# The first queries squared ahead of the other tiles' turns, and the last norm taken tile by tile

**Profile.** The page is one execution under the profiler, slowest core; times in us unless marked ns, Lnnn a source line. Parts: engine busy times, 40 slices in busy tenths (PEclk is TensorE's granted clock), DMA queues, the critical chain, the costliest instruction groups (busy, mean ns, idle before and its releaser), DMA issues. The chain is left out here.

```text
span 677.3 us, 18329 instructions; the slowest of 8 cores (667.5 to 677.3 us)
## 1 busy us (share of the span) xinstructions
PE 579.2 (86%) x7375; PEld 330.1 (49%) x7395; DVE 491.6 (73%) x690; ACT 432.1 (64%) x933; POOL 241.5 (36%) x280
## 2 busy tenths in 40 slices
PE   3479999999999985589999988879999999989873
PEld 1312333334334332246666666546666666666562
DVE  4777577777777515778788886788888888888632
ACT  6403567676676774357787776757777777877543
POOL 4018265445351300343434432343243344333310
PEclk9955699999999996679999999999999999999985
DMA  4765061232100000011142113311233033110110
GB/s 116 184 138 108 25 133 32 72 81 63 32 25 10 1 1 0 4 29 33 34 126 72 33 34 86 97 48 33 67 105 84 23 122 90 27 29 9 34 32 9
DMA packets 30673, 38.68 MB, mean 57 GB/s; under 512 B 7134, under 2 KB 20860, under 8 KB 30588
## 3 DMA queue, kind: packets, MB, share of 16 engines
q1 hardware_dynamic: 26892, 35.40, 19.6%
q0 software_dynamic: 3120, 1.83, 2.1%
q10 hardware_dynamic: 576, 0.26, 0.2%
HBM read 24.70 MB, written 2.88 MB: 41 GB/s over the span
## 5 line engine op out<-in xcount | busy, mean ns | idle before, releaser
L855 ACT ACTIVATE arena<-bank 128x464 f32<-128x464 f32 (+3 forms) x256 | 121.7, 527 | 88.5 <-PE bank L1054 61.1
L1385 DVE TENSOR_REDUCE arena<-bank 128x1 f32<-128x1024 f32 (+3 forms) x128 | 138.2, 1120 | 41.6 <-PE bank L1037 31.0
L753 POOL TENSOR_TENSOR arena<-arena 128x1024 f32<-128x1024 f32 x41 | 96.7, 2359 | 88.5 <-DVE arena L1505 88.2
L1035 PE MATMUL bank<-arena 73*128 73x512 bf16 (+3 forms) x256 | 81.3, 404 | 14.3 <-DMA arena<-kx 7.6
L1130 PE MATMUL bank<-wqk,arena 128*128 128x512 f32 x164 | 85.1, 644 | 1.3 <-ACT arena L876 0.7
L1054 PE MATMUL bank<-arena 76*128 76x464 bf16 (+3 forms) x256 | 81.3, 364 | 1.5 <-ACT arena L855 1.5
L767 POOL TENSOR_TENSOR arena<-arena 128x1024 f32<-128x1024 f32 x20 | 38.1, 1906 | 118.1 <-DVE arena L1530 118.1
L1178 PE MATMUL bank<-ident,arena 128*128 128x128 f32 (+2 forms) x488 | 62.5, 272 | 19.8 <-DVE arena L1516 14.3
L1178 PEld LDWEIGHTS bank<-ident,arena 128*128 128x128 f32 (+2 forms) x488 | 50.6, 144 | 41.1 <-DVE arena L1516 18.7
L1516 DVE TENSOR_TENSOR arena<-arena 128x1024 f32<-128x1024 f32 x41 | 50.1, 1221 | 23.5 <-ACT arena L899 13.9
L1070 PE MATMUL bank<-arena 128*9 128x464 f32 (+3 forms) x512 | 64.6, 546 | 0.4 <-ACT arena L855 0.4
(11 more groups left out here) (158 smaller groups left out, 951.8 us busy)
## 6 DMA issues: line engine op xcount, KB each, us to landing
arena<-arena SPq DMA_DIRECT2D x150, 64.0 KB, 2.0
wqk<-in_L_ffn_Wqkv SPq DMA_DIRECT2D x12, 512.0 KB, 4.1
arena<-kx SPq DMA_DIRECT2D x48, 96.0 KB
wv<-in_L_ffn_Wqkv SPq DMA_DIRECT2D x6, 512.0 KB, 5.4
wo<-in_L_ffn_Wo SPq DMA_DIRECT2D x24, 128.0 KB, 3.0
w<-in_L_ffn_W SPq DMA_DIRECT2D x6, 341.0 KB, 3.3
kx<-table_room SPq DMA_DIRECT2D x4, 384.0 KB, 5.0
qx<-table_room SPq DMA_DIRECT2D x3, 384.0 KB, 3.8
```

Of the source, the lines that this page charges most:

```text
L753: gp.tensor_tensor(qkr[:, s], qkr[:, s], rots[:, s], ALU.add).then_inc(done, 1)
L855: act.activation(ring[:, n % 8, lo:TQ], bank[:, 4 + n % 3, lo:TQ], ACT.Exp, scale=SCALE1).then_inc(exp_done, 1)
L1035: last = mm(bank[:, b, 0:n], qst[0:MASKED, g, h, P * t:P * t + P], kst[0:MASKED, g, 2 * c + j, h, 0:n], start=True, stop=True)
L1385: ve.tensor_reduce(pmax[:, u % 2, t, c:c + 1], src, AX.X, ALU.max).then_inc(piece_read, 1)
```

**Timings so far.**

| what | value |
|---|---|
| time, median of 3 runs | 680.27 us (677.17 to 680.89) |
| profiled execution, its own time | 679.08 us |
| its span, slowest core (all cores) | 677.3 us (667.5 to 677.3) |
| TensorE matmul busy | 579.2 us (86%) |
| VectorE busy | 491.6 us (73%) |
| ScalarE busy | 432.1 us (64%) |
| GpSimd busy | 241.5 us (36%) |

**Computes.**

```python
x = x + layernorm(attention(layernorm(x)))            # 16 heads of 8, causal
y = layernorm(x)
for i in range(6):
    y = attn_layer(shift_tokens(y), ...) + y          # l2norm of q and k, rotary, window of 32
    y = ffn_layer(shift_tokens(y), ...) + y           # norm, a * gelu(gate) @ W2
x = x + layernorm(y)
```

**Patch.** At the entry, ScalarE takes all roots first (with only tile 0's copy between them), squares the first queries, and then copies the turned tiles 1 to 3. TensorE turns these tiles between the queries' and the keys' projection. VectorE's correction of one column at the edge of the own rows moves behind the first cosine product. At the exit, each own tile has its own turn, moments, root, sum and store; the steps of the first of the two are placed within the last pair's feed-forward (the `ahead` argument). The norm reads the turned tile from the bank and uses the two statistics instructions in place of the sums, the subtraction and the product.

```diff
-        def run(steps, places):
+        def run(steps, places, ahead=None):
             for _, _, k, step in sequence(places):
+                if ahead and k == NTILE - 1 and step in ahead:
+                    ahead[step]()
                 steps[step](k)
...
-            sp.wait_ge(all_done, 1)
-            sp.dma_start(out.rearrange("(t p) c -> p t c", p=P), z[:, FIRST:NQ, :]).then_inc(out_done, 16)
-            sp.wait_ge(out_done, 16)
+            for i in range(NQ - FIRST):
+                sp.wait_ge(all_done, i + 1)
+                sp.dma_start(out[P * i:P * i + P, :], z[:, FIRST + i, :]).then_inc(out_done, 16)
+            sp.wait_ge(out_done, 16 * (NQ - FIRST))
...
             for n, root in enumerate(ROOTS):
                 root_of(*root)
-                if n in (4, 6, 7):
-                    input_turned((4, 6, 7).index(n))
-            input_turned(3)
+                if n == 4:
+                    input_turned(0)
...
                                bank[:, 2 * s:2 * s + 2, :].rearrange("p b n -> p (b n)"), ACT.Square).then_inc(done, 1)
+                if (n, s) == (1, 0):
+                    for t in range(1, NQ):
+                        input_turned(t)
...
-            run(steps, ACT_AT)
-
-            act.wait_ge(last_ready, 1)
-            act.activation(x[:, FIRST:NQ, :]..., bank[:, 0:2, 64 * FIRST:64 * NQ]..., ACT.Copy).then_inc(last_read, 1)
-            own = slice(FIRST, NQ)
-            inverse_root(stat[:, 4, own], stat[:, 5, own], stat[:, 2, own], mean_square, LAST_ROOT, mean_log, scale_ready)
+            def last_root(i):
+                n, s = len(ROOTS) + i + 1, FIRST + i
+                act.wait_ge(mean_square, n)
+                act.activation(stat[:, 4, s:s + 1], moments[:, i, 0, 7:8], ACT.Ln, bias=eps_x[:, 0:1]).then_inc(mean_log, 1)
+                act.wait_ge(mean_log, n)
+                act.activation(stat[:, 2, s:s + 1], stat[:, 4, s:s + 1], ACT.Exp, scale=-0.5).then_inc(scale_ready, 1)
+
+            run(steps, ACT_AT, ahead={"norm": lambda: last_root(0)})
+            last_root(1)
...
                 project(k, 0, 1).then_inc(q_proj, 1)
+                if k == 0:
+                    for t in range(1, NQ):
+                        turn_input(t)
...
                 project(k, 1, 1).then_inc(k_proj, 1)
                 if k == 0:
-                    for t in range(1, NQ):
-                        turn_input(t)
                     pe.wait_ge(resid_ready, 2 * NQ)
...
-            pe.wait_ge(x_done, 2 * len(FEEDS))
-            for t in range(FIRST, NQ):
+            def turn_last(i):
+                t = FIRST + i
+                pe.wait_ge(x_done, 2 * fed(TILES.index((L - 1, t))))
                 for h in range(2):
                     r = 64 * h
-                    last = pe.transpose(bank[:, h, 64 * t:64 * t + 64], ...)
-            last.then_inc(last_ready, 1)
+                    last = pe.transpose(bank[:, 2 * i + h, 0:64], ...)
+                last.then_inc(last_ready, 1)
+
+            run(steps, PE_AT, ahead={"centre": lambda: turn_last(0)})
+            turn_last(1)
...
-            ve.wait_ge(resid_ready, 2 * FIRST)
-            edge = P * FIRST
-            ve.tensor_scalar(resid[64:P, edge:edge + 1], resid[64:P, edge:edge + 1], first[64:P, :], None, ALU.mult).then_inc(edge_ready, 1)
+            def fix_edge():
+                ve.wait_ge(resid_ready, 2 * FIRST)
+                edge = P * FIRST
+                ve.tensor_scalar(resid[64:P, edge:edge + 1], resid[64:P, edge:edge + 1], first[64:P, :], None, ALU.mult).then_inc(edge_ready, 1)
...
                 ve.tensor_tensor(qkr[:, s], projected(s), tab(l, t, s, 0).to_broadcast([P, H, DH]), ALU.mult).then_inc(done, 1)
+                if (n, s) == (1, 0):
+                    fix_edge()
...
-            run(steps, DVE_AT)
-            ve.wait_ge(last_read, 1)
-            own = slice(FIRST, NQ)
-            scale = norm(own, x[:, own, :], z[:, own], zsq[:, own], mean_square, scale_ready, LAST_ROOT)
-            step(ve.tensor_tensor(z[:, own], z[:, own], scale, ALU.mult))
-            ve.tensor_tensor(z[:, own], kept[:, own, :], z[:, own], ALU.add).then_inc(all_done, 1)
+            def last_moments(i):
+                ve.wait_ge(last_ready, i + 1)
+                m = moments[:, i, 0, :]
+                step(ve.bn_stats(m[:, 0:6], bank[:, 2 * i:2 * i + 2, 0:64]))
+                ve.bn_aggr(m[:, 6:8], m[:, 0:6]).then_inc(mean_square, 1)
+
+            def last_sum(i):
+                n, t = len(ROOTS) + i + 1, FIRST + i
+                ve.wait_ge(mean_square, n)
+                ve.wait_ge(scale_ready, n)
+                step(ve.tensor_scalar(z[:, t, :]..., bank[:, 2 * i:2 * i + 2, 0:64], moments[:, i, 0, 6:7], stat[:, 2, t:t + 1], ALU.subtract, ALU.mult))
+                ve.tensor_tensor(z[:, t, :], kept[:, t, :], z[:, t, :], ALU.add).then_inc(all_done, 1)
+
+            run(steps, DVE_AT, ahead={"gain": lambda: last_moments(0), "gated": lambda: last_sum(0)})
+            last_moments(1)
+            last_sum(1)
```

More of the change, by code:

```diff
@@ L207 @@
 ROOTS = [("z", 0), ("z", 1), ("x", 0), ("z", 2), ("x", 1), ("z", 3), ("x", 2), ("x", 3)]
-LAST_ROOT = len(ROOTS) + 1
 def schedule():
@@ L392, in build @@
         k_ss = sem("k_ss")
-        last_read = sem("last_read")
         last_ready = sem("last_ready")
@@ L781, in load_exp_ln @@
                 act.add_instruction(mybir.InstLoadActFuncSet(name=nc.get_next_instruction_name(), act_func_set_id=6))
[L783 to L788, removed]
             act.dma_start(ident[:, :], a["c_ident"]).then_inc(ident_in, 16)
@@ L984, in _ @@
             }
-            run(steps, ACT_AT)
-            act.wait_ge(last_ready, 1)
-            act.activation(x[:, FIRST:NQ, :].rearrange("p t (h c) -> p h t c", h=2),
-                           bank[:, 0:2, 64 * FIRST:64 * NQ].rearrange("p h (t c) -> p h t c", c=64), ACT.Copy).then_inc(last_read, 1)
-            own = slice(FIRST, NQ)
-            inverse_root(stat[:, 4, own], stat[:, 5, own], stat[:, 2, own], mean_square, LAST_ROOT, mean_log, scale_ready)
+            def last_root(i):
[6 more added lines that the diff above has]
+            last_root(1)
         @block.tensor
@@ L1290, in _ @@
             }
-            run(steps, PE_AT)
-            pe.wait_ge(x_done, 2 * len(FEEDS))
-            for t in range(FIRST, NQ):
+            def turn_last(i):
+                t = FIRST + i
+                pe.wait_ge(x_done, 2 * fed(TILES.index((L - 1, t))))
                 for h in range(2):
                     r = 64 * h
-                    last = pe.transpose(bank[:, h, 64 * t:64 * t + 64],
-                                        resid[r:r + 64, P * t + h:P * t + h + P], ident[r:r + 64, r:r + 64])
-            last.then_inc(last_ready, 1)
+                    last = pe.transpose(bank[:, 2 * i + h, 0:64], resid[r:r + 64, P * t + h:P * t + h + P], ident[r:r + 64, r:r + 64])
+                last.then_inc(last_ready, 1)
+            run(steps, PE_AT, ahead={"centre": lambda: turn_last(0)})
+            turn_last(1)
         @block.vector
@@ L1309, in step @@
                 ve.wait_ge(vec_step, count[0])
[L1311 to L1321, removed]
             def split(raw, parts, ready, before):
@@ L1597, in _ @@
             ve.wait_ge(bias_in, 16 * 8)
-            run(steps, DVE_AT)
-            ve.wait_ge(last_read, 1)
-            own = slice(FIRST, NQ)
-            scale = norm(own, x[:, own, :], z[:, own], zsq[:, own], mean_square, scale_ready, LAST_ROOT)
-            step(ve.tensor_tensor(z[:, own], z[:, own], scale, ALU.mult))
-            ve.tensor_tensor(z[:, own], kept[:, own, :], z[:, own], ALU.add).then_inc(all_done, 1)
+            def last_moments(i):
[7 more added lines that the diff above has]
+                ve.wait_ge(scale_ready, n)
+                step(ve.tensor_scalar(z[:, t, :].rearrange("p (h c) -> p h c", h=2), bank[:, 2 * i:2 * i + 2, 0:64], moments[:, i, 0, 6:7], stat[:, 2, t:t + 1], ALU.subtract, ALU.mult))
+                ve.tensor_tensor(z[:, t, :], kept[:, t, :], z[:, t, :], ALU.add).then_inc(all_done, 1)
+            run(steps, DVE_AT, ahead={"gain": lambda: last_moments(0), "gated": lambda: last_sum(0)})
+            last_moments(1)
+            last_sum(1)
 _STAGE_2 = [f"L0_ffn_{n}" for n in ("Wqkv", "q_scale", "k_scale", "Wo", "ln_g", "ln_b", "W1", "b1", "W2", "b2")]
```

**Effect.** Change in run time: -1.1%.

The changed kernel takes 679.58 us (median of 20 runs, 670.36 to 710.69), and the kernel before 684.98 us over its 20 runs (677.17 to 721.77). In 11 of the changed kernel's runs one die or both are at a lower granted clock and the time is 1 to 6% above the 672.37 us that is the median of the others; without such runs of either kernel the ratio of the two kernels is 0.9888, 95% interval [0.9854, 0.9923], about 7.6 us less.

A forecast was written before the change was run, and what follows sets the result against it. The prediction took one chain of small steps, no engine's throughput, to set the pace at the two changed places, entry and exit. Sum: 680.3 - 4.7 (entry) - 2.4 (exit) = 673.2 us, range 670.0 to 676.3.

The forecast's parts named there:

- this step: Entry of the local layers: squaring before the copies starts the squares 4.9 us earlier; about 4.7 us gained.
- the edge operation: Entry, VectorE: the one-column correction (0.21 us) moves behind the first cosine product and onto the chain.
- The last norm: Exit: last transposes to last sum takes 2.3 us at most, likely 2.1, instead of 4.52; about 2.4 us gained.
- The first tile's norm: Exit: the norm of the tile other than the last falls into waits of the last feed-forward.
- The step on the store: End of the kernel: the store, on half the bytes, keeps nearly its latency.
- The base of the sum: Whole kernel: 680.3 us for the kernel before, from which the gains of 4.7 and 2.4 us were subtracted.
- The rival of the forecast: Filling: earlier entry keeps TensorE at lower clock longer, losing the entry's gain, about 678 us; within 0.5% 0.10, slower 0.02.

**Why the time fell as forecast in size but lay outside the range.**

**The main cause of the gain is ScalarE's order at the entry of the local layers.** It squared the first queries only after copying the turned tiles 1 to 3, although TensorE had finished the queries about 3.8 us after their first pass. With the squares first they begin 3.85 us after the first query pass instead of 8.6 to 9.2 us, and the first turn of the queries comes at 11.65 us instead of 16.38 us (median of eight cores). That is 4.7 us, and it stays: with the change of the entry alone, the median span of a core was 669.5 us against 674.2 us in runs of the kernel before beside it. With TensorE's order put back and ScalarE's kept, the squares still began at 3.85 us and only 0.6 to 1.0 us were lost again. The forecast of 4.7 us for this step held over the cores; on core 0, from which it was worked out, the step gave 4.4 us. There the squares came 4.75 us earlier and not 4.9, and the edge operation that moved onto the chain delayed the sine product by 0.35 us, not by its own 0.21 us, because the sine product had overlapped the cosine product's end by 0.08 us and now waits 0.27 us after it.

**The last norm.** The forecast was 2.3 us at most from the last transposes to the last sum, instead of 4.52 us. It measured 2.23 to 2.33 us (median 2.29), a gain of 2.2 us. The first tile's norm did vanish in waits: the time from the last output projection to the last feed-forward product was the same in both kernels on cores with the same clock (9.8 us on core 0).

**The step on the store was wrong.** The forecast said that the store, on half the bytes, keeps nearly its latency. From the last sum to the end it went from 3.26 to 2.17 us, 1.1 us less. The bytes are worth about 0.2 us of that: with the new norm and one store of 128 KB the end came 2.3 to 2.5 us after the sum. The rest, 0.9 us, goes with one packet of instructions. In the old kernel it fell among the store's packets, and the last seven or eight of these were late; with the old norm and the store held back until that packet had passed, the same 128 KB landed 1.8 to 1.9 us after their issue instead of 2.6 to 2.9. With the new norm the packet comes earlier against the store, 0.3 to 0.6 us after the last sum instead of 1.2 to 1.6 us, and has all but passed when the store moves. What starts it at that moment was not found, so it is luck that the new norm gains by it.

**The base of the sum is the step that failed.** The forecast time was 673.2 us with a range to 676.3 us; 679.58 us was measured. The forecast took 680.3 us, the median of three runs that lay within 4 us of each other, as the level of the kernel before, and its range allowed for the size of the gain and hardly for that level. Over twenty runs, with these three among them, the same kernel has a median of 684.98 us and reaches 721.77 us, and twelve of the twenty lie above all of the three. That is 4.7 us of the 6.4 us by which the forecast was too low; the other 1.7 us are the difference of the two medians, 5.4 us against the 7.1 us of the forecast. The change was subtracted from a level that three runs did not show; what sets the level of a run stays open.

**The size of the gain** came out near the forecast, but in part by luck. The entry gave 4.7 us, the last norm 2.2 us, and two terms that the forecast did not have gave more: the store 1.1 us, and the filling of the local layers, from the first turn of the queries to the first attention product, 1.3 us. Together they are 9.3 us. The measured ratio of the two kernels, 0.9888, is 7.6 us, and its interval, 5.2 to 9.9 us, holds both that and the 7.1 us of the forecast. The median spans of single cores, 664.9 us for the changed kernel (118 cores) and 674.2 us for the kernel before (74 cores, in runs that were not made beside it), lie 9.3 us apart.

**The rival of the forecast**, that the earlier entry leaves TensorE at its lower clock for longer in the filling and hands the gain back, did not come about; it was rather the opposite. The filling took 21.5 us in the mean of 24 cores with the old entry and 20.2 us in that of 24 cores with the new one, and on core 0 the granted clock in it was 0.73 before and 0.91 after. TensorE stands idle for 5.14 us before the first turn of the queries in the changed kernel, and for 8.06 us in the kernel before:

```profile
277.88 1.08 PE L1178 MATMUL bank<-ident,arena 64*128 64x64 f32 x8 [8.06 <-DVE arena L1516]
```

That the shorter wait is what keeps the clock up was not tested. The first query passes ran at 0.50 after the change, its lower level of 1.2 GHz, behind a stretch in which TensorE mostly waited (busy for 0.68 us of the 4.46 us before them on core 0); their loads came 0.85 us apart, as before the change. The Trainium skill, page "TensorE: Matmul & The Clock Gate", section "Part 1: The HAM clock gate", says that the throttled state is the default and that activity releases it; the 0.50 behind the waits and the 1.00 of dense stretches (core 0 before the change, 311 to 657 us) agree.

In the profile of the changed kernel the middle of the local layers was 350.1 us instead of 347.0 us (medians of the cores), which looks like a gain handed back. But with the entry alone it was 347.6 us, and with the exit alone 348.6 us; over 40 cores its length follows the time lost in a few short falls of the clock, whose number differs between cores of the same kernel; and the median core of that one execution (668.6 us) was 3.7 us slower than that of all 20 runs of the changed kernel. So this belongs to that execution and is not shown to be a cost of the change.

**What to carry to other kernels.**

Where engines work in a fixed order, look at each place where a chain begins anew, and put the operation that the longest chain waits for ahead of the copies that nobody needs yet; the timeline shows it as an operation whose input was complete long before it starts. At the end of a kernel, take all that concerns an earlier tile into the waits of the last one, and read the DMA view behind the last store, since a transfer of instructions can fall among its packets. A level from three runs is not a base for a narrow range when the runs of a kernel on eight cores spread by several per cent.

**What the hardware showed beyond that.**

Where one packet of instructions on queue q14 (8 KB) fell among the packets of a 128 KB store, the time from issue to landing was 2.5 to 3.0 us on 16 cores; where it came ahead of them, 1.8 to 2.0 us on 16 others. The transfer moved at 289 to 301 GB/s in its best slices either way (core 0): only the last seven or eight of 272 packets were late, and the end of the kernel came later behind the last of them too (1.0 to 1.2 us against 0.74 to 0.85 us). Halving the store from 128 to 64 KB took only about 0.2 us off its end (2.33 us and 2.17 us from the last sum, medians of eight cores).
